# Reordering the first transfers of a two-layer graph network kernel, moving one tile's normalisation to ScalarE, and changing the counts of TensorE's idle turns

### Which function is being tuned?

```python
    h = jnp.maximum(_layernorm(x, axis=-1), 0.0)
    x = x + _L0_gnn_ref(h, adj, adj, ...)
    h = jnp.maximum(_layernorm(x, axis=-1), 0.0)
    x = x + _L1_gnn_ref(h, adj, weight, bias, node_w, edge_w)

def _L0_gnn_ref(x, adj_a, adj_b, W_sa, a_sa, W_gcnb, b_gcnb, Wa, ba, Wb, bb):
    type_sum_a = adj_a @ x
    type_sum_b = adj_b @ x
    attn_a = sigmoid(concatenate([type_sum_a, x], axis=1) @ Wa.T + ba)
    attn_b = sigmoid(concatenate([type_sum_b, x], axis=1) @ Wb.T + bb)
    h = x @ W_sa
    s_left, s_right = h @ a_sa[0, :Hd], h @ a_sa[0, Hd:]
    scores = s_left[:, None] + s_right[None, :]
    e = where(adj_a != 0, exp(-leaky_relu(scores, 0.01)), 0.0)
    attn = e / (sum(e, axis=1, keepdims=True) + 1e-05)
    x_a = attn @ h
    x_b = adj_b @ (x @ W_gcnb) + b_gcnb
    return sigmoid(attn_a * x_a + attn_b * x_b)
```

### What does the change do?

The load of the first weights is issued ahead of the rows; the load of `vecs` (biases) moves from ScalarE's queue to the end of this list on SyncE's. Tile 0 is normalised by ScalarE into the same buffer, with a ReLU in it, under its own semaphore. VectorE takes two of the four products with `avec` before it waits for the rows. The idle turns go from 190, 10 and 32 to 150, 26 and 42.

```diff
-WARM_TURNS = (190, 10, 32)
+WARM_TURNS = (150, 26, 42)
...
         def _(sp):
+            sp.dma_start(wall[:, :, 0:WT], w_all[:, :, 0:WT]).then_inc(w_loaded, 16)
             for n, (a, z) in enumerate(X_PARTS):
                 sp.dma_start(xall[:, a:z, :], x[a * P:z * P, :].rearrange("(t p) d -> p t d", p=P)).then_inc(x_loaded[n], 16)
-                if n == 0:
-                    sp.dma_start(wall[:, :, 0:WT], w_all[:, :, 0:WT]).then_inc(w_loaded, 16)
             sp.dma_start(wall[:, :, WT:], w_all[:, :, WT:]).then_inc(late_w_loaded, 16)
+            sp.dma_start(vecs[:, :], v_all[0, V_BG:V_END].partition_broadcast(P)).then_inc(v_loaded, 16)
...
                 for n, (a, z) in enumerate(X_PARTS):
-                    if t == a:
+                    if t == max(a, 1):
                         pool.wait_ge(norm_ok, n + 1)
...
-            for t in range(X_PARTS[0][1]):
+            for t in range(1, X_PARTS[0][1]):
                 normalise(t)
...
             act.dma_start(avec[:, :], v_all[0, V_A:V_BG].partition_broadcast(P)).then_inc(a_loaded, 16)
-            act.dma_start(vecs[:, :], v_all[0, V_BG:V_END].partition_broadcast(P)).then_inc(v_loaded, 16)
...
+            act.wait_ge(norm_ok, 1)
+            nc.scalar.activation(hrow[:, 0, :], xall[:, 0, :], ACT.Relu, bias=shift[:, 0:1], scale=rstd[:, 0:1]).then_inc(xn0_ok, 1)
             weight_high(G_GC)
...
             first_rows, weights = x_stats(0), weight_steps()
-            for _ in range(X_PARTS[0][1] + 4):
+            for _ in range(2):
+                next(weights)
+            for _ in range(X_PARTS[0][1]):
                 next(first_rows)
             for _ in itertools.zip_longest(first_rows, weights):
                 next(first_rows, None)
...
             def turn_pair(p):
 
-                pe.wait_ge(xn_ok, 2 * (p + 1))
+                if p == 0:
+                    pe.wait_ge(xn0_ok, 1)
+                pe.wait_ge(xn_ok, 2 * p + 1)
```

More of the change, by code:

```diff
@@ L183, in build @@
         dve, st_ok, norm_ok = sem("dve"), sem("st_ok"), sem("norm_ok")
-        xn_ok, xt_mm, xt_hi, xt_lo = sem("xn_ok"), sem("xt_mm"), sem("xt_hi"), sem("xt_lo")
+        xn_ok, xn0_ok, xt_mm, xt_hi, xt_lo = sem("xn_ok"), sem("xn0_ok"), sem("xt_mm"), sem("xt_hi"), sem("xt_lo")
         h_ok, hi_ok, lo_ok, turn_mm, turn_out = sem("h_ok"), sem("hi_ok"), sem("lo_ok"), sem("turn_mm"), sem("turn_out")
```

### What did one profiled run look like?

How to read it: one execution, slowest core, us unless ns; L and a number is a source line. 1 busy time by engine, 2 the same in 40 slices (tenths; PEclk the granted TensorE clock), 3 DMA queues, 4 the chain that set the end, 5 groups by cost and what they waited for, 6 DMA issues and landing times.

```text
span 460.8 us, 10544 instructions; the slowest of 8 cores (458.0 to 460.8 us)
## 1 busy us (share of the span) xinstructions
PE 436.8 (95%) x4083; PEld 380.6 (83%) x4083; DVE 405.8 (88%) x953; ACT 356.5 (77%) x700; POOL 74.9 (16%) x131
## 2 busy tenths in 40 slices
PE   8698999788999999999999999999999999998697
PEld 8577988567888888888888888888888888897475
DVE  1798859899999999999999999999999985578984
ACT  1234789999998999889889898989899943548770
POOL 1136400023325221223010101010101000000000
PEclk9989999989999999999999999999999999999799
DMA  6927400355868696768665646465655212810001
GB/s 179 272 60 109 76 2 2 52 79 78 116 112 106 108 137 119 105 113 124 104 106 87 106 82 110 76 110 83 110 88 104 30 48 66 232 47 1 1 1 38
DMA packets 38530, 41.24 MB, mean 89 GB/s; under 512 B 5680, under 2 KB 29392, under 8 KB 38480
## 3 DMA queue, kind: packets, MB, share of 16 engines
q0 software_dynamic: 16432, 24.93, 38.2%
q1 hardware_dynamic: 21280, 14.69, 11.7%
q10 hardware_dynamic: 768, 0.95, 0.8%
HBM read 61.65 MB, written 3.83 MB: 142 GB/s over the span
## 4 chain that ended last, share of the span: by engine, by line
PE 79%; DVE 10%; ACT 5%; DMA 4%; issue 2%; SPq 0%; DVEq 0%; ACTq 0%
PE acc L1260 30%; PE acc L1272 29%; PE acc L234 6%; PE acc L1385 5%; DMA work<-in_x 4%; ACT work L430 1%; DVE work L789 1%; DVE yv L1035 1%; DVE yv L776 1%; PE turn L1163 1%; DVE stats L697 1%; PE acc L1337 1%; ACT work L471 1%; ACT yv L404 1%; PE acc L1338 1%
## 5 line engine op out<-in xcount | busy, mean ns | idle before, releaser
L1272 PE MATMUL acc<-yv,work 128*128 128x257 f16 x1352 | 171.0, 274 | 6.3 <-DVE work L735 4.6
L1260 PE MATMUL acc<-yv,work 128*128 128x258 f16 x1352 | 169.7, 273 | 0.0
L1272 PEld LDWEIGHTS acc<-yv,work 128*128 128x128 f16 x1352 | 131.4, 98 | 26.6 <-DVE work L735 6.0
L1260 PEld LDWEIGHTS acc<-yv,work 128*128 128x128 f16 x1352 | 130.8, 97 | 18.3
L430 ACT ACTIVATE work<-work,bcol 128x256 f32<-128x256 f32 x338 | 141.9, 500 | 5.2 <-DVE work L735 5.2
L789 DVE SCALAR_TENSOR_TENSOR work<-work 128x256 f32<-128x256 f32 (+3 forms) x181 | 116.5, 648 | 1.6 <-ACT work L430 1.6
L735 DVE SCALAR_TENSOR_TENSOR work<-work 128x1280 f16<-128x1280 f16 (+1 forms) x65 | 100.2, 1543 | 2.9 <-ACT work L471 2.9
L471 ACT ACTIVATE work<-work 128x1280 f16<-128x1280 f32 (+1 forms) x65 | 84.8, 1306 | 7.3 <-DVE work L789 6.9
L336 POOL DMA_DIRECT2D work<-in_strips x65 | 35.3, 543 | 244.7 <-PE acc L1272 225.3
L234 PE MATMUL acc<-whi,ht 128*128 128x256 f16 (+2 forms) x224 | 41.5, 281 | 4.7 <-DVE ht L723 3.1
L234 PE MATMUL acc<-wlo,ht 128*128 128x256 f16 (+2 forms) x112 | 31.4, 280 | 0.0
(11 more groups left out here) (167 smaller groups left out, 544.4 us busy)
## 6 DMA issues: line engine op xcount, KB each, us to landing
work<-in_strips POOLq DMA_DIRECT2D x52, 320.0 KB, 4.7
work<-in_strips POOLq DMA_DIRECT2D x13, 384.0 KB, 4.7
xin<-in_x SPq DMA_DIRECT2D x13, 256.0 KB, 3.3
work<-h_rows SPq DMA_DIRECT2D x2, 1536.0 KB, 11.8
work<-in_x SPq DMA_DIRECT2D x3, 768.0 KB, 16.2
mask<-in_strips POOLq DMA_DIRECT2D x13, 128.0 KB, 4.7
h_rows<-hparts SPq DMA_DIRECT2D x13, 128.0 KB, 1.8
mask<-in_strips POOLq DMA_DIRECT2D x13, 80.0 KB, 4.9
```

Of the source, the lines that this page charges most:

```text
L1260: nc.tensor.matmul(bank_a(i)[:, 0:D + 2], a_ring[:, k % AR, j - a, c], yv[:, j, (Y_HI, Y_LO)[q], :], start=(j == 0 and q == 0), stop=(j == ...
L1272: mm = nc.tensor.matmul(bank_w(i)[:, 0:D + 1], x_ring[:, k % XR, q, j - a, c], yv[:, j, (V_HI, V_CROSS)[q], 0:D + 1], start=(j == 0 and q ...
```

### What were the times without the change?

| what | value |
|---|---|
| time, three executions | 462.82 us median (461.78 to 515.94) |
| the profiled execution's own time | 462.58 us |
| its span on the slowest core (core 1) | 460.8 us |
| busy share of the span: PE, DVE, ACT, POOL | 95%, 88%, 77%, 16% |
| slices 1 and 2 of 40 (11.5 us each): what DMA moved | 179 and 272 GB/s |
| loads of the first stage: first weights, second weights, `avec`, `vecs` | 518, 514, 256, 257 KB |
| parts of the rows in the first 45 us: two parts of 512 KB, three of 768 KB | 10.5 and 16.2 us from issue to landing (median) |

### What was expected?

It took the first 30 us as bound by loads, then a VectorE, ScalarE and TensorE chain; 0.5 us late turns against about 1.3 us from the clock gave -0.5 to -1 us, partly lost later: 462.2 us, between 460.0 and 464.6.

### What happened to the run time?

| | median, us | range, us | executions |
|---|---|---|---|
| before | 462.18 | 461.68 to 515.94 | 9 |
| after | 463.56 | 462.84 to 463.87 | 9 |

A forecast was written before the change was run, and what follows sets the result against it.

The forecast's parts named there:

- The exchanged loads gain nothing: Start of kernel: rows land near 12.5 us, VectorE reaches second part's statistics about 18 us as before; earlier landing gains almost nothing.
- ScalarE's tile keeps the turned pairs in time: Before first projection: POOL's tiles start near 18 instead of 15.91 us; ScalarE takes one, both pairs turned before split weights.
- The last idle turns end near 23.9 us, 0.5 us late: TensorE before first projection: turns after the pairs grow from 42 to 68, 1.6 us more, ending 0.5 us late.
- The projection's clock stays at 1 and gives back 1.3 us: First projection: TensorE enters without its 2.5 us gap; clock of 0.56 may stay at 1, worth about 1.3 of 2.79 us.
- The rival: TensorE idle 12.2 to about 17 us, 68 turns take 8 us instead of 4; near 466.5 us, no own chance given.
- a small gain: Whole kernel: the terms' sum of -0.5 to -1 us, partly lost in later waits.

### Why the kernel became slower, and where the prediction failed

The main cause is the idle turns. Their new counts, 150, 26 and 42 instead of 190, 10 and 32, put alone into the kernel before, gave 463.21 us, 1.0030 times its time (1.0018 to 1.0043). With the old counts put back, the changed kernel took 461.93 us, 0.9999 times (0.9990 to 1.0007). The whole change measured 1.0027 (1.0017 to 1.0038). In the traces the operands of the first projection were ready at 21.9 us before and 22.0 us after (means of eight cores), while the projection started at 22.0 and 23.9 us. In between TensorE worked off turns that nobody reads.

Two things add up in them. There are 26 more turns between the first transposes and the projection, and 40 fewer ahead of them leave TensorE idle for 3.5 us instead of 1.5 us in the mean, after which its granted clock was at 0.50 to 0.71 from 17 to 20 us. The 26 more turns at full clock take the 68 of them to 4.12 us from 2.67 us; at the clock that was granted they took 5.25 us in the mean. With the first count changed alone, the time was 1.0003 times before (0.9993 to 1.0012), although the clock fell on every core. With only the later counts changed it was 1.0014 (1.0005 to 1.0024), and there only the three cores whose clock fell started the projection 1.9 us late, the others 0.3 us.

Lateness itself is not the loss. Over the cores of all the traces, about the first microsecond by which the projection came late after its operands cost very little, and the rest its full length. The changed kernel was 1.85 us late in the mean, and the adjacency stage behind the projections started 0.91 us later than before, of which 0.13 us are the operands and about 0.8 us the turns.

Taken point by point:

- **The exchanged loads gain nothing: right.** The prediction had the rows land at 12.5 us and VectorE come to its next rows at about 18 us, as before. The rows landed at 12.03 us on the slowest core. VectorE began the second part's statistics at 16.7 us in the mean both before and after. The rows now come last and have all their small steps still ahead of them, which takes as long as the weights' steps took behind the later weights.
- **ScalarE's tile keeps the turned pairs in time: right for the first pair, not for the second.** With the old counts of turns the operands were ready at 21.93 us, against 21.89 us before, though the scale and shift came later (15.8 and 17.4 us on the slowest cores). In the changed kernel the second pair stands behind 26 idle turns, and on seven of eight cores it was turned only after the split weights were ready (22.15 and 21.65 us on core 2). That is not seen to cost anything, as the first projection started later still. No run has ScalarE's tile alone, so what the tile itself does is not shown.
- **The last idle turns end near 23.9 us, 0.5 us late: this term was mis-sized.** The projection started at 23.88 us in the mean, but that agreement is luck. The 68 turns were priced at 4.1 us at full clock and took 2.68 + 2.57 = 5.25 us. And "0.5 us late" was counted from 23.45 us, the start on core 1, the slowest one, which the prediction's rows are from. The eight cores started at 20.98 to 23.45 us before, 22.04 us in the mean, so that the delay was 1.84 us.
- **The projection's clock stays at 1 and gives back 1.3 us: this is the step that failed.** The clock did stay at 1.00 on all eight cores, and on core 1 the twelve matmuls of the first projection had taken 2.79 us at a clock of 0.56. But only cores 1 and 5 had a low clock there before; the other six had nothing to win. And even on these two the 1.3 us was not on offer: slow matmuls had partly filled a wait that TensorE has behind them anyway, and counted to the start of the adjacency stage the low clock had cost about 0.35 and 0.15 us. In the mean of eight cores that is less than 0.1 us to be gained, against about 0.8 us that the turns cost at the same point. Core 1 is also the one core, of the eight, that became faster, from 460.8 to 459.5 us, but mainly because its operands were ready 1.25 us earlier in that execution (23.30 and 22.05 us). The six cores with a full clock before started the projection 1.8 to 3.3 us later.
- **The rival (40 fewer turns, the clock falls, first projection 4 us late, 466.5 us): right in its mechanism, too large in its size.** The clock fell on all eight cores. But it came back after part of the 68 turns, so these took 5.25 us and not 8 us, and the projection was 1.84 us later. About half of that came back, because TensorE had waits to spare behind the first projections. The measured 463.56 us is inside the range that was given, but on the slower side, where the prediction had a small gain. The fall of the clock was left out of the sum and kept for a case beyond the range; it was the usual case.

The Trainium skill, in "TensorE: Matmul & The Clock Gate", section "What's actually happening", says that idle time drops the array's clock from 2.4 to 1.2 GHz and activity restores it; the granted clock of 0.50 on core 4 of the kernel with the new counts alone, after 5.10 us of idle TensorE, agrees. The same page's section "Wait — 56ns, not 53.3ns?" puts a 128-column matmul at about 107 ns cold and 56 ns warm. Here 26 turns took 18.68 to 21.46 us up to the next transposes, 107 ns each, in the changed kernel on core 2, and 18.19 to 19.64 us, 56 ns each, on core 6 of the kernel with 190, 26 and 42 turns: both agree.

Left open: the stretch from the last adjacency matmul to the end was 0.27 us longer after than before in the mean of one profile each. It comes from cores 0, 5 and 7 alone, at 75.5 or 75.6 us instead of 74.8 us, with a granted clock of 0.74 from 420 to 440 us where the other cores had 0.83 or 1.00. Nothing in the change reaches that stretch. The kernel before with the new counts alone does not show it and has the whole loss, and the changed kernel with the old counts shows it on cores 3 and 4 and has no loss, so it isn't needed for the loss. No run leaves the idle turns out altogether, so what they are worth at all is not shown.

### What carries over to other kernels?

Filler work that keeps TensorE's clock up stands in the same queue as the real work. Its count has a ceiling, the time at which the real operands are ready plus the wait that the real work has to spare behind them (here about 1 us), and the ceiling has to hold when the filler runs at the lower clock. Put the filler ahead of the long gap, where it makes the gap shorter, and don't move it behind the gap: with 190 turns ahead of it 20 of the 24 cores profiled kept a clock of 1.00 from 17 to 20 us, with 150 turns 2 of 24. When cores share a program but not a timing, read such a stretch on all of them: a low clock or a wait that only the slowest core shows is no gain for the kernel, since another core becomes the slowest. And price a slow stretch by what it does to the next stage's start, not by its own length: 1.4 us more in the first projection had cost that core 0.35 us.

### What did the runs show of the hardware that was not expected?

- After nearly the same gap the clock did not always do the same. Core 2 before had a gap of 2.97 us and stayed at 1.00 to 23 us. In the changed kernel core 2 had 3.33 us and was at 0.70 from 17 to 20 us. In the kernel before with the new counts alone core 6 had 3.3 us and stayed at 1.00. In the changed kernel with the old counts core 0 had only 1.49 us, and 0.68 us more before the first transposes, and was at 0.65 from 17 to 20 us. The Trainium skill, "TensorE: Matmul & The Clock Gate", section "What's actually happening", also warns that the number of slow matmuls varies from run to run of one kernel.
- Exchanging two transfers of about half a megabyte in their queue did not just exchange their times. On core 7 VectorE's first use of the rows moved from 9.40 to 12.03 us, 2.6 us later, and its first use of the weights from 12.88 to 8.72 us, 4.2 us earlier. `vecs` had also been taken out of their way, so that the two effects are not told apart.
